# Layer-0 edges of a graph network: one VectorE product in four pieces, one addition in two

### What does this kernel compute?

```
x0, x1 = up0[snd], up1[snd]             # gathered node rows: 1 scalar part, 3 vector parts, 64 channels each
tpw = (silu(...edge_rbf...) @ M4).reshape(-1, 4, C)      # four path weights of an edge
sh0, sh1 = edge_sh[:, 0], edge_sh[:, 1:]
m0e = tpw[:, 0]*x0*sh0 + tpw[:, 3]*einsum('ecx,ex->ec', x1, sh1)*inv3
m1e = tpw[:, 1]*x0*sh1 + tpw[:, 2]*x1*sh0
msg0, msg1 = segment_sum(m0e, rcv), segment_sum(m1e, rcv)
```

### Which lines change?

The products of the dots, over 8 x 3 x 64 elements of each partition, are made by four instructions of 2 x 3 x 64 elements. The addition of `tmp` to `msg`, over 3 x 4 x 64 elements, is made by two instructions, of 2 x 4 x 64 and 1 x 4 x 64 elements. The waits ahead of the first piece are those of the one instruction, and the last piece carries its signal.

```diff
     K = 2 * B
+    PIECE = 2
     BOTH = 3
...
                 def total(i, k):
 
                     eng.wait_ge(s_use.sem, s_use.at(i, k))
-                    m = msg[:, k % 4, 0:BOTH, :, :]
-                    eng.tensor_tensor(m, m, tmp[:, k % 4, 0:BOTH, :, :], ALU.add).then_inc(s_msg.sem, 1)
+                    for t in range(0, BOTH, PIECE):
+                        two = slice(t, min(t + PIECE, BOTH))
+                        m = msg[:, k % 4, two, :, :]
+                        ins = eng.tensor_tensor(m, m, tmp[:, k % 4, two, :, :], ALU.add)
+                    ins.then_inc(s_msg.sem, 1)
...
                             eng.wait_ge(dv.sem, dv.at(i, n))
-                            k1 = own(eng.tensor_tensor(dots[:, :, :, :], gb[:, g, :, 1:4, :], bc(sh[:, g, :, 1:4], 3, [P, 8, 3, C]), ALU.mult))
+                            for t in range(0, 8, PIECE):
+                                two = slice(t, t + PIECE)
+                                ins = eng.tensor_tensor(dots[:, two, :, :], gb[:, g, two, 1:4, :], bc(sh[:, g, two, 1:4], 3, [P, PIECE, 3, C]), ALU.mult)
+                            k1 = own(ins)
```

### What did one profiled run look like?

One profiled execution on the slowest core, in us unless ns is written; L12 is line 12 of the kernel. 1 busy time (PEld: TensorE's weight loads), 2 busy tenths in 40 slices (PEclk: granted clock), 3 DMA queues, 4 the chain that ended last, 5 costly groups with the idle time before them and its releaser, 6 DMA issues. The chain is left out here.

```text
span 8659.5 us, 62295 instructions
## 1 busy us (share of the span) xinstructions
PE 2609.0 (30%) x11329; PEld 1778.1 (21%) x11329; DVE 5377.4 (62%) x9193; ACT 2173.2 (25%) x5055; POOL 5271.8 (61%) x5323
## 2 busy tenths in 40 slices
PE   4677777776777767000000000004100000000000
PEld 4344444444444446000000000003100000000000
DVE  7566777666777757465565565564455655655657
ACT  3566666566666644000000000001000000000001
POOL 4555556555666653666666666647666666666664
PEclk8788888888888889555555555557655555555555
DMA  7455555545555557565565555643455655655656
GB/s 236 136 149 152 151 153 155 148 146 147 158 153 165 161 141 185 157 189 183 178 192 181 183 187 181 186 160 94 136 177 178 190 183 178 190 183 181 188 177 210
DMA packets 821679, 1467.60 MB, mean 169 GB/s; under 512 B 215770, under 2 KB 552287, under 8 KB 821085
## 3 DMA queue, kind: packets, MB, share of 16 engines
q0 software_dynamic: 250192, 671.13, 29.2%
q1 hardware_dynamic: 571404, 795.57, 27.0%
HBM read 754.20 MB, written 713.36 MB: 169 GB/s over the span
## 5 line engine op out<-in xcount | busy, mean ns | idle before, releaser
L1782 POOL DMA_INDIRECT gb_g<-table,ix_g x3126 | 2969.5, 950 | 1561.0 <-issue 940.0
L665 POOL DMA_INDIRECT gb<-table,ix x1563 | 1668.6, 1068 | 1126.6 <-DMA ix<-in_src_cols 653.2
L1888 DVE SCALAR_TENSOR_TENSOR gb_g<-gb_g,same_g,wv 128x256 f32<-128x256 f32 x3024 | 1448.9, 479 | 1326.0 <-DVE gb_g L1888 523.8
L1050 PE MATMUL pm<-ident,tl 128*4 128x128 f32 x2 | 0.7, 373 | 4700.2 <-DMA tl<-sums 4700.2
L698 PE MATMUL po<-parts,sel 128*128 128x256 f32 x3930 | 1152.7, 450 | 724.8 <-ACT ost L764 582.4
L1815 ACT ACTIVATE ww<-ee 128x132 f32<-128x132 f32 (+3 forms) x102 | 28.5, 280 | 4206.8 <-issue 2354.9
L698 PEld LDWEIGHTS po<-parts,sel 128*128 128x128 f32 x3930 | 846.6, 224 | 998.9 <-issue 782.3
L1050 PEld LDWEIGHTS pm<-ident,tl 128*4 128x4 f32 x2 | 0.2, 81 | 4701.0 <-DMA tl<-sums 4701.0
L1876 DVE TENSOR_TENSOR wv<-gb_g,ww 128x1024 f32<-128x1024 f32 x782 | 954.8, 1221 | 0.0
L837 DVE TENSOR_TENSOR pt<-gb,pt 128x256 f32<-128x256 f32 x392 | 167.0, 426 | 805.4 <-ACT pt L758 519.6
L764 ACT ACTIVATE ost<-po 128x1024 f32<-128x1024 f32 x393 | 406.3, 1034 | 498.9 <-remote 361.4
(11 more groups left out here) (291 smaller groups left out, 4173.0 us busy)
## 6 DMA issues: line engine op xcount, KB each, us to landing
sums<-gb_g SPq DMA_DIRECT2D x780, 528.0 KB
sums<-ost SPq DMA_DIRECT2D x393, 512.0 KB
gb_g<-table,ix_g POOLq DMA_INDIRECT x3126
gb<-table,ix POOLq DMA_INDIRECT x1563
table<-f SPq DMA_DIRECT2D x48, 520.0 KB
x<-in_x SPq DMA_DIRECT2D x50, 256.0 KB
at<-in_rbf SPq DMA_DIRECT2D x100, 128.0 KB
hT_d<-hT SPq DMA_DIRECT2D x49, 256.0 KB
```

What stands on the lines that cost most here:

```text
L665: eng.indirect_dma_start(out=gb[:, g, j, 0:4, :].rearrange("p a c -> p (a c)"), out_offset=None, in_=q.table0[:, :], in_offset=bass.Indire ...
L1782: eng.indirect_dma_start(out=gb[:, p, j, 0:FR], out_offset=None, in_=q.table1[:, :], in_offset=bass.IndirectOffsetOnAxis(ap=ix[:, p, j:j + ...
L1888: ins = eng.scalar_tensor_tensor(rows[:, t0 + t, 0:D], row, same[:, t:t + 1], wv[k % 2][:, j, :], ALU.mult, ALU.add)
```

### How long did it take before?

| what | value |
|---|---|
| time, median of 3 runs | 8632.17 us (8615.82 to 8663.22) |
| profiled execution: time / span | 8661.23 us / 8659.5 us |
| VectorE busy, whole span | 5377.4 us (62%) |
| GpSimd busy, whole span | 5271.8 us (61%) |
| TensorE, ScalarE busy, whole span | 2609.0 us (30%), 2173.2 us (25%) |
| dots (L834), 128x1536 | 196 instructions, 343.1 us, mean 1751 ns |
| addition (L808), 128x768 | 393 instructions, 375.1 us, mean 955 ns |
| dots instructions from 1000 to 3000 us | 141 |
| VectorE busy from 1000 to 2000 us, and from 2000 to 3000 us | 703.40 us, 726.71 us |

### What was predicted before the run?

The loop was taken as bursts at VectorE's pace, then stalls until transfers catch up. Of 69 us of added VectorE time four tenths, 28 us, comes through: 8632 + 28 is 8660 us, range 8605 to 8735 us.

### Faster or slower?

The kernel now needs 1.9% more time.

| what | before | after |
|---|---|---|
| time, median of 10 runs each, same chip | 8623.22 us (8576.99 to 8663.22) | 8780.89 us (8745.94 to 8856.40) |
| ratio to before, 95% interval | | 1.0191 [1.0153, 1.0228] |
| profiled execution, span | 8659.5 us | 8782.7 us |
| VectorE busy, whole span | 5377.4 us | 5440.4 us |
| GpSimd busy, whole span | 5271.8 us | 5175.7 us |

A forecast was written before the change was run, and what follows sets the result against it.

The forecast's parts named there:

- The price of the pieces: Dots and addition on VectorE: five added instructions a pair of tiles, 0.07 us each, 0.35 us a pair, 69 us over 196 pairs.
- What became of that time: Loop stalls, 4.0 us of VectorE idle a pair, hide part; in bursts four tenths of 69 us comes through, 28 us.
- The stall was read as a wait for stores: ScalarE's 256.9 us idle ahead of the eviction, 1000 to 3000 us, was taken to end with a store of four tiles ago.
- The strongest way to the other side: Loop stalls end at the stores' pace, every piece hides, gathers are less disturbed: 8620 us; within 0.5% had chance 0.55.

### Why was the prediction wrong?

The change cut VectorE's long product (the dots) into four pieces and its addition into two. The prediction priced the pieces at 69 us of VectorE time and let the loop's stalls, VectorE's idle time ahead of the first product of a tile, hide six tenths of it. The main cause of the 158 us is that the stalls hid nothing and grew: in the profiled executions VectorE's idle time ahead of first products rose from 805.4 to 892.4 us, 87 us of the 145 us by which the loop grew, and the other 58 us are near the price of the pieces themselves.

The runs show that the stalls grow through GpSimd's gathers of node rows (ratios are to the kernel before on the same chip). Pieces cut down until they took the VectorE time of the whole instructions (products for 56 of 64 channels, additions for 58) still lost 2.2%, ratio 1.0222 [1.0183, 1.0262]. The same pieces against whole instructions, both with the gathers left out of the loop, took 7836.00 and 7827.74 us, a difference of 0.1%, and the stalls were gone.

How the pieces do it is argued from the traces and not shown alone. Long dots held gathers up (the longest took 2.52 us, the mean was 1072 ns), and such breaks in the stream of gathers may have ended stalls early; in pieces the gathers run on (longest 1.47 us, mean 1004 ns). For this speaks a run in which GpSimd clears a tile and waits for that behind the fourth of every eight gathers: with this pause the kernel in pieces took 0.9637 of the time before [0.9589, 0.9685], and the kernel with whole instructions 0.9722 [0.9676, 0.9768].

Point by point:

- **The price of the pieces was right.** The prediction took 0.07 us that does not shrink for every added VectorE instruction, 0.35 us a pair of tiles and 69 us in all. The trace after has 0.21 us for the dots and 0.07 us for each addition.
- **What became of that time was the step that failed.** The prediction let stalls hide six tenths of it, on the ground that VectorE idles 4.0 us a pair of tiles, and came to 28 us. The stalls hid nothing and grew, by 0.44 us a pair over the whole loop. An idle time hides work only if what ends it is independent of that work; here the stall is set by the run of gathers, and the edit changed that run. VectorE's time mattered on its own, too: padding of the same length with whole instructions cost 1.1%, ratio 1.0114 [1.0073, 1.0155]. That loss and the 2.2% of the pieces at equal time add up to more than the change's 1.9%, and how they combine was not settled.
- **The stall was read as a wait for stores, and that was wrong.** The prediction took the "remote" release of ScalarE's eviction for a store of four tiles ago. The trace before has the wait for that store as an instruction of its own: of the 344.3 us that ScalarE idled ahead of evictions from 1000 to 3000 us, 343.0 us ended with TensorE's signal that its sums were done, and stores held it for 1.3 us. With every store kept and the gathers left out, the eviction's only wait is for TensorE too, 68.5 us in 1500 us, and the kernel takes 0.91 of its time.
- **The strongest way to the other side had the effect on the gathers right and its sign wrong.** The prediction gave, as a rival, that smaller instructions leave gathers less disturbed, and that this would bring the time to 8620 us. They were less disturbed (mean 1004 in place of 1072 ns), and the kernel lost. It is a gain only where gathers are what the loop waits for: with the pause in the gathers put to both, whole instructions left VectorE waiting 314.7 us for gathered rows in 1500 us, pieces not at all, and the pieces took 8301.25 us against 8363.20 us.
- **The two halves.** The dots in pieces alone cost 1.28% [0.89, 1.67], the addition in pieces alone 0.19% [-0.05, 0.43]. Two fifths of the added VectorE time are the addition's, so its small cost speaks for the gathers: with the addition split alone the longest gather still took 2.53 us, with the dots split alone 1.73 us. The cost of the dots alone would fit VectorE's time as well.

Open: why TensorE's results come so late to ScalarE while gathers run back to back. A break in the gathers helps and is not needed: of 185 waits of ScalarE of more than 1.5 us ahead of the instructions that read TensorE's results, from 1000 to 3000 us of the trace before, 51 ended in a break of more than 0.6 us between gathers and 49 beside a gather of more than 1.2 us, conditions that make 38% of that waiting time; 85 ended while gathers ran at their usual pace. No run took that path apart, none separated GpSimd's instructions from the data they move, and neither the length nor the place of the pause was varied.

### What carries over to other kernels?

Before an idle time is counted as room for more work, find what ends it, and ask whether the edit changes that. Before a wait is read by its likeliest cause, look for the wait instruction of each cause in the trace: the one for the stores stood there by itself, and in the stall shown that wait was over 11.8 us before the eviction started. A long VectorE instruction can also pace GpSimd's gathers, as the dots did here (2.48 us beside them, against a median of 0.95 us), and shortening it may feed a stream of gathers that other engines suffer from; look at the longest and the mean gather, not the median. If stalls come with bursts of gathers, try a short pause inside the burst: here one of 1.5 us in every eight gathers gave 2.8% with whole instructions, and pause and pieces together 3.6%.

### What did the runs show of the hardware?

- In one stall ScalarE started on TensorE's results 14.9 us after their recorded end (2102.70 to 2117.60 us) while gathers ran back to back, and the trace has TensorE's signal at 2117.58 us; without gathers its waits for `po` were at most 0.7 us in the stretch from 500 to 2000 us, as the waits of the whole kernel without gathers show:

```profile
ACT ost L770 <- PE po L704: 68.5, 149, 0.7
```

- A gather issued beside one dots instruction of 1.75 us took 2.48 us; beside four pieces of 0.55 us one took 1.29 us. The Trainium skill, "SBUF — State Buffer", section "SBUF: two separate sides", tells of an exclusive lock on the SBUF ports that VectorE and GpSimd share as a harm to the transfers GpSimd issues, and says that TensorE and ScalarE never wait for others at their SBUF ports. Here whole instructions, which delay those transfers, were 1.9% faster than pieces, and no run traced to a port what holds TensorE's results back.
- Slowing GpSimd down made the kernel faster: a clear of 0.97 us and the wait for it in every eight gathers brought 8600.07 us to 8363.20 us, with VectorE's instructions whole and nothing else changed.
